# A state-space kernel on one core: the order of two small VectorE operations at a tile's end, and of the slots of the step projection

**Trace summary.** How to read it: one execution, slowest core, us unless ns; L and a number is a source line. 1 busy time by engine, 2 the same in 40 slices (tenths; PEclk the granted TensorE clock), 3 DMA queues, 4 the chain that set the end, 5 groups by cost and what they waited for, 6 DMA issues and landing times. The chain is left out here.

```text
span 2748.8 us, 31113 instructions
## 1 busy us (share of the span) xinstructions
PE 2347.0 (85%) x8292; PEld 1442.8 (52%) x8292; DVE 2024.0 (74%) x2994; ACT 1672.1 (61%) x3830; POOL 2009.7 (73%) x1077
## 2 busy tenths in 40 slices
PE   6899999999999999999999999999999865339994
PEld 4555555555555555555555555555555435326662
DVE  1788888888888878888888888888888883663212
ACT  5776776677667767777777777767776633101223
POOL 1788888888888888888888888888888880036762
PEclk8999999999999999999999999999999995559997
DMA  5688888888888888888888888888888887314455
GB/s 165 114 149 145 146 153 145 147 146 150 150 145 147 149 150 159 156 151 156 146 148 150 149 146 146 150 149 144 148 149 148 143 154 215 107 31 83 102 99 146
DMA packets 294695, 390.03 MB, mean 142 GB/s; under 512 B 16864, under 2 KB 206560, under 8 KB 294560
## 3 DMA queue, kind: packets, MB, share of 16 engines
q0 software_dynamic: 215760, 257.98, 60.9%
q1 hardware_dynamic: 77280, 130.65, 14.4%
q10 hardware_dynamic: 1584, 0.54, 0.1%
HBM read 124.36 MB, written 34.08 MB: 58 GB/s over the span
## 5 line engine op out<-in xcount | busy, mean ns | idle before, releaser
L1033 POOL TENSOR_TENSOR da<-da,cb 128x1024 f32<-128x1024 f32 x512 | 1330.0, 2598 | 308.7 <-DVE first L939 290.2
L934 DVE TENSOR_TENSOR_SCAN da<-da,pv 128x512 f32<-128x512 f32 x1024 | 1193.9, 1207 | 17.7
L754 PE MATMUL pv<-mv,ut 128*128 128x512 f32 x2048 | 1024.9, 627 | 165.8 <-DVE da L934 165.8
L552 ACT ACTIVATE da<-dl,rate 128x256 f32<-128x256 f32 x2048 | 842.6, 496 | 63.2 <-PE pY L779 60.6
L754 PEld LDWEIGHTS pv<-mv,ut 128*128 128x128 f32 x2048 | 391.1, 197 | 555.3 <-DVE da L934 284.1
L649 PEld LDWEIGHTS pp<-xnT,w_in 128*128 128x128 f32 x1024 | 211.6, 207 | 102.8 <-issue 73.4
L649 PE MATMUL pp<-xnT,w_in 128*128 128x256 f32 x1024 | 259.5, 400 | 4.0 <-ACT xnT L445 4.0
L928 DVE TENSOR_TENSOR pv<-pv,first 128x16 f32<-128x16 f32 x512 | 91.2, 178 | 232.1 <-PE pv L754 207.9
L675 PE MATMUL pp<-tmp,wdiag 128*128 128x256 f32 x1024 | 239.5, 382 | 0.0
L675 PEld LDWEIGHTS pp<-tmp,wdiag 128*128 128x128 f32 x1024 | 191.4, 189 | 76.9 <-issue 54.4
L1041 POOL DMA_DIRECT2D da<-da x128 | 166.1, 1298 | 83.7 <-POOL da L1033 82.6
(11 more groups left out here) (152 smaller groups left out, 2870.8 us busy)
## 6 DMA issues: line engine op xcount, KB each, us to landing
da<-da POOLq DMA_DIRECT2D x128, 1024.0 KB, 8.3
cb<-c_rows SPq DMA_DIRECT2D x128, 512.0 KB, 5.3
da<-da POOLq DMA_DIRECT2D x128, 512.0 KB, 6.3
da<-da POOLq DMA_DIRECT2D x128, 256.0 KB, 6.9
xo<-seq SPq DMA_DIRECT2D x32, 256.0 KB, 5.4
seq<-xo SPq DMA_DIRECT2D x32, 256.0 KB, 4.4
w<-in_w SPq DMA_DIRECT2D x16, 512.0 KB, 5.4
x_in<-seq SPq DMA_DIRECT2D x31, 256.0 KB, 4.7
```

What stands on the lines that cost most here:

```text
L552: ins_ = act.activation(da[et][:, :, n, :], dl[q][:, et, :].rearrange("p (b t) -> p b t", b=NB), ACT.Exp, scale=rate[c // NC][:, et, n:n + 1])
L754: mm = pe.matmul(pv[u % 2][:, h * HN:(h + 1) * HN, :], ut[q][b][:, et * P:(et + 1) * P], mv[q][b][:, h * HN:(h + 1) * HN, :], start=True, ...
L934: dve.tensor_tensor_scan(a[:, to], a[:, to], v[:, to], 0.0, ALU.mult, ALU.add).then_inc(s["scan_done"], 1)
L1033: pool.tensor_tensor(h, h, cb[:, b, :], ALU.mult).then_inc(s["p_done"], 1)
```

**Timings so far.**

| quantity | value |
|---|---|
| median of three runs | 2755.9 us (2753.88 to 2756.88) |
| time of the profiled execution | 2750.71 us |
| its span | 2748.8 us |
| mean granted TensorE clock | 0.924 of full speed |
| PE (TensorE) busy | 2347.0 us, 85% |
| DVE (VectorE) busy | 2024.0 us, 74% |
| POOL (GpSimd) busy | 2009.7 us, 73% |
| ACT (ScalarE) busy | 1672.1 us, 61% |

**Task.**

```python
dbc = jnp.einsum('ble,re->blr', xb, xp_w)             # x projection
delta = softplus(jnp.einsum('blr,er->ble', delta, dtw) + dtb)   # step projection
dA = jnp.exp(delta[..., None] * -jnp.exp(a_log))
mi = delta[..., None] * Bm[:, :, None, :] * xb[..., None]
def scan_fn(carry, inp):
    h, v = carry
    v = BETA * v + mi_t
    h = dA_t * h + v
    y_t = jnp.einsum('ben,bn->be', h, C_t)
y = (y + dp * xb) * silu(z)
return jnp.einsum('ble,de->bld', y, ow)
```

**Change tried.**

`first_boundary` takes the product for a tile's first unit out of `scan_unit`. It is now issued at the end of the tile before (for tile 0: at the end of the last chunk), behind the last scan and ahead of the copy of the states into `hlast`. The copy itself becomes a `tensor_reduce` with max over an axis of length one. In the tables of TensorE, `x_proj` goes from slot 5 to 4 and `dt_proj` from 6 to 5, `out_proj` from 4 and 5 to 5 and 6, `b_transpose` from 7 to 9 and `x_transpose` from 8 to 7. On VectorE `residual` goes from 6 to 7, and the four `moving` from 7, 11, 12, 13 to 11, 12, 13, 14. On ScalarE `square` goes behind `xc_silu`, `dbc_copy` ahead of `x_norm`, and the logarithm of softplus ahead of the last four exponentials of tile 2.

```diff
--- before.py
+++ after.py
@@ -585,16 +585,17 @@
                      ("own", exps(1, 0, N)),
                      ("own", z_silu(0)),
                      ("own", z_silu(1)),
-                     ("pre", square),
                      ("back", keep_xc),
                      ("front", xc_silu),
+                     ("pre", square),
                      ("own", exp_ln),
+                     ("front", dbc_copy),
                      ("pre", x_norm),
                      ("own", exps(2, 0, 8)),
-                     ("front", dbc_copy),
                      ("front", softplus_in),
-                     ("own", exps(2, 8, N)),
+                     ("own", exps(2, 8, 12)),
                      ("front", softplus_ln),
+                     ("own", exps(2, 12, N)),
                      ("pre", xnT_scale),
                      ("own", exps(3, 0, 8)),
                      ("own", set_next_skip),
@@ -819,14 +820,14 @@
                      (3, "own", z_part(1)),
                      (4, "back", skip_term(2)),
                      (4, "back", n_sum(2)),
-                     (4, "late", out_proj(0)),
-                     (5, "late", out_proj(1)),
-                     (5, "front", x_proj),
-                     (6, "front", dt_proj),
-                     (7, "front", b_transpose),
-                     (8, "pre", x_transpose),
+                     (4, "front", x_proj),
+                     (5, "late", out_proj(0)),
+                     (5, "front", dt_proj),
+                     (6, "late", out_proj(1)),
+                     (7, "pre", x_transpose),
                      (8, "back", skip_term(3)),
                      (8, "back", n_sum(3)),
+                     (9, "front", b_transpose),
                      (10, "pre", x_part(0)),
                      (11, "front", u_block(0)),
                      (12, "front", u_block(1)),
@@ -907,19 +908,22 @@
                                       ALU.mult).then_inc(s["moving_done"], 1)
                 return f
 
+            def first_boundary(g, c, et):
+
+
+                dve.wait_ge(s["a_done"], ET * g + et + 1)
+                if c:
+                    dve.wait_ge(s["h_done"], NU * (g - 1) + NB * (et + 1))
+                if starts_layer(c):
+                    dve.memset(first[:, et, :], 0.0).then_inc(s["first_done"], 1)
+                else:
+                    dve.tensor_tensor(first[:, et, :], a0[et][:, 0, :], hlast[:, et, :], ALU.mult
+                                      ).then_inc(s["first_done"], 1)
+
             def scan_unit(g, c, u):
                 et, b = unit(u)
                 a = da[et][:, b, :, :].rearrange("p n t -> p (n t)")
                 if b == 0:
-                    dve.wait_ge(s["a_done"], ET * g + et + 1)
-
-                    if c:
-                        dve.wait_ge(s["h_done"], NU * (g - 1) + NB * (et + 1))
-                    if starts_layer(c):
-                        dve.memset(first[:, et, :], 0.0).then_inc(s["first_done"], 1)
-                    else:
-                        dve.tensor_tensor(first[:, et, :], a0[et][:, 0, :], hlast[:, et, :], ALU.mult
-                                          ).then_inc(s["first_done"], 1)
                     dve.wait_ge(s["first_done"], ET * g + et + 1)
                 else:
                     dve.wait_ge(s["h_done"], NU * g + u)
@@ -933,13 +937,19 @@
                     to = slice(h * half, (h + 1) * half)
                     dve.tensor_tensor_scan(a[:, to], a[:, to], v[:, to], 0.0,
                                            ALU.mult, ALU.add).then_inc(s["scan_done"], 1)
-                dve.wait_ge(s["scan_done"], 2 * NU * g + 2 * u + 2)
                 h_end = da[et][:, b, :, BT - 1]
                 if b < NB - 1:
+                    dve.wait_ge(s["scan_done"], 2 * NU * g + 2 * u + 2)
                     dve.tensor_tensor(first[:, et, :], a0[et][:, b + 1, :], h_end, ALU.mult
                                       ).then_inc(s["h_done"], 1)
-                else:
-                    dve.tensor_copy(hlast[:, et, :], h_end).then_inc(s["h_done"], 1)
+                    return
+                if et < ET - 1:
+                    first_boundary(g, c, et + 1)
+                elif c < GC - 1:
+                    first_boundary(g + 1, c + 1, 0)
+                dve.wait_ge(s["scan_done"], 2 * NU * g + 2 * u + 2)
+                dve.tensor_reduce(hlast[:, et, :], h_end.rearrange("p (n o) -> p n o", o=1), AXX, ALU.max
+                                  ).then_inc(s["h_done"], 1)
 
             def gate(et):
 
@@ -973,20 +983,21 @@
                 step_input(g, c)
                 for b in range(NB):
                     moving(b)(g, c)
+                first_boundary(g, c, 0)
 
             items = [(1, "back", gate(1)),
                      (3, "own", zero_carry),
                      (5, "back", gate(2)),
-                     (6, "late", residual),
-                     (7, "front", moving(0)),
+                     (7, "late", residual),
                      (8, "front", correction),
                      (9, "front", step_size),
                      (9, "back", gate(3)),
                      (10, "front", step_input),
-                     (11, "front", moving(1)),
-                     (12, "front", moving(2)),
-                     (13, "front", moving(3)),
-                     (13, "own", gate(0))]
+                     (11, "front", moving(0)),
+                     (12, "front", moving(1)),
+                     (13, "own", gate(0)),
+                     (13, "front", moving(2)),
+                     (14, "front", moving(3))]
 
             def main(g, c):
                 table = slots(items, g, c)
```

**Estimate beforehand.** TensorE and VectorE hold each other up by turns; the change acts where TensorE waits for scans, 5.3 us a chunk. 2.1 + 1.6 = 3.7 us, times 31 chunks 115 us, less some 20: 95 us, so 2661 us (2605 to 2725).

**Outcome.** Run time stayed within half a per cent, up by 0.46%.

| | before | after |
|---|---|---|
| median | 2756.88 us (5 runs, 2753.88 to 2758.69) | 2768.76 us (5 runs, 2767.18 to 2773.6) |
| ratio after to before | | 1.0046, 95% interval 1.0031 to 1.006 |
| profiled execution's own time, span | 2750.71 us, 2748.8 us | 2767.32 us, 2765.4 us |
| PE busy | 2347.0 us | 2349.9 us |
| DVE busy | 2024.0 us | 1888.0 us |

What follows compares the result with a forecast made beforehand.

Steps and rivals of the forecast that it cites:

- That wait should go: `correction` on VectorE waits for the logarithm 60.0 us in 29 chunks; that wait should go, 2.1 us a chunk.
- The reordering of ScalarE's list: On ScalarE, with projections a slot earlier, reordering the list should remove `correction`'s wait for the logarithm, 2.1 us a chunk.
- 0.8 us a tile, two of four tile ends count: At tile ends on VectorE: product saves 0.56 us, with the copy 0.8; two ends in VectorE-bound stretch, 1.6 us a chunk.
- the product had lasted as long as GpSimd's multiply beside it: At tile ends, product starting with GpSimd's multiply lasts as long, 2.31 beside 2.33 us; ahead of the copy about 0.2 us.
- The new places of `moving`: On VectorE, moving the `moving` products only shifts work within the stretch where TensorE waits for a scan; no gain counted.
- the 20 us taken off: Deducted from the 115 us gain for new waits among the shifted slots, as VectorE's last slots get fuller.
- The other side that it named: Copy behind product and GpSimd's multiply delays GpSimd and sums at every tile end: 0.2 us times 128, 2781 us; slower 0.07.

**Why the prediction was wrong.**

The prediction was 2661 us, faster by 95 us; the kernel took 2768.76 us, 11.9 us more than before. It gave a slower kernel a chance of 0.07.

**The main cause.** The change puts the boundary product for tile 2 ahead of three things in VectorE's list: the copy of the states, the release of GpSimd that hangs on the copy, and `correction`. This product needs tile 2's coefficients, and ScalarE has not made them when unit 7 is scanned. VectorE waits 6.3 us for them in each chunk (175.6 us in 28 waits). The copy of the states was ready all that time, and `correction` for the last 2.4 us of it. From the product of unit 6 to the opening of unit 8 it took 11.00 us instead of 10.01 (medians of 29 chunks), and TensorE stands still until the first half of unit 8 is scanned. That it is this product and no other was shown by moving it alone back behind `correction`, with all else as in the change: that stretch was 9.95 us again, and the kernel took 2732.66 us, 36 us less and 0.8% faster than the kernel before. With the VectorE part alone on the old tables the kernel took 2796.48 us, and with the same one product moved back 2743.99 us.

The Trainium skill says of this in "TensorE: Matmul & The Clock Gate", section "Architectural detail: the array is 16× 32×32, not 1× 128×128", that the queues of ScalarE and VectorE are strictly first in, first out; the traces agree, since `correction`'s input was ready at 1350.8 us and it ran at 1353.43, behind the product.

**"That wait should go" (2.1 us a chunk).** The forecast was that, with the projections a slot earlier and ScalarE's list reordered, `correction` would no longer wait for the logarithm. It went by name only. With the product for tile 2 moved back, all else as in the change, `correction` waited 108.6 us for the logarithm in 29 chunks, against 60.0 us before, since VectorE reached it sooner. The logarithm came only 1.0 us a chunk earlier (6.3 us after the product of unit 6, 7.3 before), half of the 2.1 that were counted. The prediction took TensorE's projections for the link that came last. They were not: GpSimd's sum stood in slot 7 behind its multiply of unit 6, and started 3.4 us after VectorE's product of unit 6 before and after alike, while ScalarE now waited 117.2 us in 29 chunks for it. This step failed: it read a wait by who ended it (ScalarE), and did not follow ScalarE back to GpSimd. The sum's input, which the projections feed, had led it by 0.99 us before and led it by 3.88 us after: the projections' move was real, but it did not move the sum. With the sum one slot forward on top of the change the kernel took 2635.79 us, 133 us less than the changed kernel and 121 us less than before, so more than the 95 us that were forecast were there to be had, with one link more moved. What that link gives without the projections' move was not run; by the lead of 0.99 us it would be about 31 us at most, an estimate.

**The reordering of ScalarE's list** was read as help. It put the last four exponentials of tile 2 behind the logarithm, and so behind the sum, and made the coefficients later still. With only this put back the kernel took 2727.96 us, 41 us less, and the logarithm started as early as with the change, 6.3 us after the product of unit 6: the new order gained nothing there. Its harm goes through the product that waits for these coefficients: with the order as changed and only that product moved back the kernel took 2732.66 us. The tables and this list together, without the VectorE part, gave 2748.61 us: 0.35% faster than before (ratio 0.9965). What the list's new order does by itself, on the old tables or without the VectorE part, was not run.

**"0.8 us a tile, two of four tile ends count" (1.6 us a chunk).** The first half was right in size: the product fell from 772 to 156 ns and the copy from 559 to 179 ns, 1.0 us a tile, and VectorE's busy time fell by 136 us. The second half failed. The prediction laid both tile ends on the path, as time in which VectorE is busy, and took no account of what an operation waits for at its new place. After unit 7 VectorE was waiting, not working, so a shorter operation saved nothing and an earlier one cost. After unit 11 VectorE was faster, but TensorE had work without a break there: in the kernel before it was busy for all of the 40 us from 1348 to 1388, in which units 11 and 12 lie. With the VectorE part at the three harmless tile ends, and tables and lists as before, the kernel took 2743.99 us, 0.43% less than before, so about 11 us where 50 were forecast for this term (1.6 us in 31 chunks).

**The collision moved.** The prediction was right that the product had lasted as long as GpSimd's multiply beside it. It did not ask what the multiply would meet when released later. With the VectorE part alone the multiply starts with `correction`, which then takes 2920 ns on average against 1260 ns where the product for tile 2 is moved back. In the changed kernel this did not happen: there the multiply starts just behind `correction`, which takes 1223 ns. The Trainium skill, "SBUF — State Buffer", section "SBUF: two separate sides", says that a VectorE operation with two SBUF inputs and a GpSimd operation that reads SBUF exclude each other for the whole instruction. The traces agree: in one chunk the stretched `correction` ended at 1373.85 us, 1.1 us after the multiply's end at 1372.78, which is about its undisturbed length of 1.23 us.

**The new places of `moving` and the 20 us taken off** for new waits among the shifted slots were not tested apart.

**The other side that it named** (GpSimd held back at every tile end, 2781 us) had the right sign and the wrong place: the harm was at one tile end of four, by a wait of microseconds and not by 0.2 us at each.

**What to carry to other kernels.**

Ahead of moving an operation forward in an engine's list, look up when its latest input is ready there, and what stands behind it at the new place: a wait costs all that it holds up, on other engines too, however short the operation is. When a wait is to be shortened, follow it back link by link to the last one that was itself late (here ScalarE's logarithm, then GpSimd's sum, then GpSimd's slot); moving an earlier link of the chain by itself changes nothing. See also by how much each link led the next: GpSimd's slot was late by 1.0 us only, so that by this lead most of the 133 us needed both links moved. Two operations that exclude each other collide where they happen to meet, so that taking the collision away at a short operation may hand it to a long one.

**What the runs showed of the hardware.**

After a standstill TensorE did not come back at full speed. These are the windows around the standstill of 6.24 us in the changed kernel (the column behind POOL's is the granted clock), and then the passes of v that followed it:

```profile
1344.00:1350.00 6.00, 5.82 (x23) 3.30 (x21) 2.80 (x4) 2.02 (x6) 5.73 (x3) 1.00 0.64 153
1350.00:1356.00 6.00, 0.00 (x0) 0.00 (x0) 2.75 (x6) 5.94 (x15) 2.42 (x1) 0.68 0.39 69
1356.00:1360.00 4.00, 3.94 (x8) 2.02 (x9) 3.93 (x7) 1.17 (x4) 3.38 (x3) 0.63 0.17 30
1360.00:1366.00 6.00, 6.00 (x20) 2.58 (x18) 5.90 (x9) 4.69 (x12) 5.47 (x4) 1.00 1.13 177
```

```profile
1356.06 3.42 PE L755 MATMUL pv<-mv,ut 128*128 128x512 f32 x4 [6.24 <-DVE da L938]
```

The granted clock was 1.00 (2.4 GHz) ahead of the standstill and 1.00 again from 1360 us. The 0.68 and 0.63 in the windows during and after it are averages over both levels: in the stretch from 1353 to 1358 us it was 0.50 (1.2 GHz). The four passes took 3.42 us. With the sum in slot 6 TensorE stood still for 1.81 us only, the clock was 1.00 from 1335 to 1350 us, and the four passes behind it took 2.24 us, although their second half also waited for a scan. So at the lower clock they took about 1.2 us more; elsewhere in the changed kernel's chunk, with no wait among them, the same four take 1.88 us. The slow passes are not new with the change: in the kernel before the clock was 0.50 from 1344 to 1348 us and the four took 3.78 us. So a standstill like these costs more than its length. That may be one reason why the kernel with the sum in slot 6 came out 19 us below the 2655 us that were expected of it from the chain alone; the share of this in it was not measured apart.
